# Layer norm, feature attention and soft mixture of experts on one core: Stack's copy on ScalarE, evacuations and slot copies moved in rows, prologue with gamma as a column and x of row 1 later

## What was changed

ScalarE copies the third part of `stack` (before: VectorE). In a row VectorE takes slot norms before clip 2, the q/k norms between `evac_a` 0 and 1, and the scaling of x after `evac_a` 2 and 3; ScalarE takes `evac_b` 0 before the exponential of clip 3. The high half of the context lies in `x01` and no longer in `x23` (but for the last row). In the prologue gamma is multiplied in as a column at the turned embeddings, identity and zeros are made earlier and partly on VectorE, the load of Wqkv is issued by ScalarE's queue, and x of row 1 is scaled, turned and multiplied inside row 0.

```diff
 # context of the upper heads: home
-            if g == 1:
-                return x23
-            return x01 if is_row(b, B - 1) else p_s
+            if g == 1 and not is_row(b, B - 1):
+                return x01[:, 1, 0:256].rearrange("p (j t) -> p j t", j=TILES)
+            if g == 1:
+                return x23[:, :, 384:512]
+            return (x01 if is_row(b, B - 1) else p_s)[:, :, 384:512]
...
 # SyncE, loads of the prologue
-            sp.dma_start(wqkv_f[:, :], Wqkv).then_inc(d_qkv, 16)
-            spread(gs_bc, gamma_slot, C).then_inc(d_gs, 16)
-            spread(gx_bc, gamma_x, C).then_inc(d_gs, 16)
+            for dst, src in ((gx_col, gamma_x), (gs_col, gamma_slot)):
+                sp.dma_start(dst[:, :], src.rearrange("(a n) -> a n", n=1)).then_inc(d_gs, 16)
...
 # GpSimd: prologue
+            pool.memset(ident[:, :], 1.0).then_inc(pool_id, 1)
+            pool.wait_ge(pool_id, 1)
+            pool.affine_select(out=ident[:, :], in_=ident[:, :], ...).then_inc(pool_id, 1)
             for dst, src in ((node_c, nodes), (weight_c, weights)):
...
-            pool.memset(omega_f[:, :, :], 0.0).then_inc(om_zero, 1)
-            pool.memset(s_sb[:, 0, 0, :], 0.0).then_inc(s_zero, 1)
-            pool.wait_ge(gs_s, 1)
-            pool.wait_ge(d_se, 16)
-            pool.tensor_tensor(se_g[:, :, :], se_rows[:, :, :], gs_rt ..., ALU.mult).then_inc(se_gs, 1)
...
 # GpSimd: row
                     stack_low(pool, b1)
-                    place_v(b1)
                 mask_b(b, 2)
                 mask_b(b, 3)
+                if nxt:
+                    place_v(b1)
...
 # ScalarE: prologue
+            act.dma_start(wqkv_f[:, :], Wqkv).then_inc(d_qkv, 16)
-            nc.scalar.activation(se_hi[:, :], x01[:, 1, :], ACT.Copy).then_inc(se_h, 1)
+            act.wait_ge(gs_s, 1)
+            nc.scalar.activation(se_hi[:, :], x01[:, 1, :], ACT.Copy, scale=g_col[:, 0:1]).then_inc(se_h, 1)
...
 # ScalarE: row
-                if first:
-                    xt_high(b1)
-                else:
+                if not first:
...
                 slots_high(b)
+                if first:
+                    xt_high(b1)
                 feature_exp(b, 2)
+                evac_b(b, 0)
                 feature_exp(b, 3)
-                evac_b(b, 0)
                 evac_b(b, 1)
...
                 evac_b(b, 2)
                 evac_b(b, 3)
+                if nxt:
+                    nc.scalar.activation(stacked(2), parted(), ACT.Copy).then_inc(stcp_ok, 1)
                 nc.scalar.preload_act_table_set(LN_EXP)
                 proc_copy(b, 0)
+                proc_copy(b, 1)
                 feature_exp(b, 4)
-                proc_copy(b, 1)
...
 # VectorE: prologue
+            nc.vector.memset(s_sb[:, 0, 0, :], 0.0).then_inc(s_zero, 1)
+            nc.vector.memset(omega_f[:, :, :], 0.0).then_inc(om_zero, 1)
...
+            nc.vector.scalar_tensor_tensor(g_col[:, :], gs_col[:, :], float(C) ** 0.5, gx_col[:, :], ALU.mult,
+                                           ALU.mult).then_inc(gs_s, 1)
...
+            nc.vector.tensor_tensor(se_n[:, :, :], se_rows[:, :, :], ..., ALU.mult).then_inc(se_ok, 1)
             dve.wait_ge(d_rows, 16)
             qkv_bias(b0)
             squares(dve, b0)
             qk_norms(b0)
-            nc.vector.tensor_tensor(se_n[:, :, :], se_g[:, :, :], ..., ALU.mult).then_inc(se_ok, 1)
...
-            ln_stats(b1)
             dve.wait_ge(se_h, 1)
-            nc.vector.tensor_tensor(se_lo[:, :], x01[:, 1, :], se_hi[:, :].bitcast(F32),
-                                    ALU.subtract).then_inc(se_l, 1)
+            nc.vector.scalar_tensor_tensor(se_lo[:, :], x01[:, 1, :], g_col[:, 0:1], se_hi[:, :].bitcast(F32),
+                                           ALU.mult, ALU.subtract).then_inc(se_l, 1)
             stack_low(dve, b0)
+            ln_stats(b1)
...
-            ln_apply(b1)
...
 # VectorE: row
                 token_maxima(b)
+                slot_maxima(b)
                 if first:
-                    xt_low(b1)
-                slot_maxima(b)
+                    ln_newton(b1)
+                    ln_scale(b1)
...
                 clip(b, 1)
-                clip(b, 2)
                 slots_norm(b, 0)
                 slots_norm(b, 1)
+                clip(b, 2)
                 clip(b, 3)
-                if nxt:
+                if nxt and not first:
                     qkv_bias(b1)
                 slots_low(b)
+                if first:
+                    xt_low(b1)
                 evac_a(b, 0)
+                if first:
+                    qkv_bias(b1)
+                if nxt:
+                    qk_norms(b1)
                 evac_a(b, 1)
                 if nxt:
-                    qk_norms(b1)
                     qk_newton(b1)
                 if nxt2:
-                    ln_apply(b2)
-                if nxt:
-                    stack_again(b1)
+                    ln_newton(b2)
                 evac_a(b, 2)
                 evac_a(b, 3)
+                if nxt2:
+                    ln_scale(b2)
...
 # TensorE: waits and order
-                    if nxt:
-                        after(pe, qkvs_ok, count(b, 1, 3))
-                    else:
-                        after(pe, ec_ok, count(b, 1, 2))
+                    after(pe, slv_ok, count(b, 2, 4))
...
-            def hidden(b, first, half):
+            def hidden(b, first, nxt, half):
...
-                elif not first:
-                    after(pe, cs_ok, count(b, 2, 0))
+                elif nxt:
+                    after(pe, qkvs_ok, count(b, 1, 2))
                 else:
-                    pe.wait_ge(qkvs_ok, 2)
+                    after(pe, ec_ok, count(b, 1, 1))
                 for m in (2 * half, 2 * half + 1):
+                    if m == 1 and not first:
+                        after(pe, cs_ok, count(b, 2, 0))
...
-            pe.wait_ge(pool_id, 5)
+            pe.wait_ge(pool_id, 2)
...
-                if nxt:
+                if nxt and not first:
                     qkv_product(b1)
                 slots_transposed(b)
+                if first:
+                    transposes(b1)
                 scores(b, 0)
                 scores(b, 1)
+                if first:
+                    qkv_product(b1)
                 if not first:
-                    lump_high(bp, nxt, False)
+                    lump_high(bp, False)
```

More of the change, by code:

```diff
@@ L118, in build @@
         bout_bc = sb("bout_bc", [128, 128])
-        gx_bc = sb("gx_bc", [128, 128])
         gx_col = sb("gx_col", [128, 1])
-        gs_bc = sb("gs_bc", [128, 128])
-        gs_rt = sb("gs_rt", [128, 128])
+        gs_col = sb("gs_col", [128, 1])
+        g_col = sb("g_col", [128, 1])
         se_rows = sb("se_rows", [128, NCH, 128])
-        se_g = sb("se_g", [128, NCH, 128])
         se_n = sb("se_n", [128, NCH, 128])
@@ L194, in build @@
         d_col = sem("d_col")
-        se_gs = sem("se_gs")
         d_se = sem("d_se")
@@ L382, in _ @@
             sp.dma_start(w1_f[:, :], w1).then_inc(d_w1, 16)
-            sp.dma_start(gx_col[:, :], gamma_x.rearrange("(a n) -> a n", n=1)).then_inc(d_w1, 16)
             sp.dma_start(w2_sb[:, :, :], w2.rearrange("(c p) d -> p c d", p=128)).then_inc(d_late, 16)
@@ L409, in _ @@
         def _(pool):
+            pool.memset(ident[:, :], 1.0).then_inc(pool_id, 1)
+            pool.wait_ge(pool_id, 1)
+            pool.affine_select(out=ident[:, :], in_=ident[:, :], compare_op=ALU.is_equal, fill=0.0, base=0,
+                               pattern=[[-1, 128]], channel_multiplier=1).then_inc(pool_id, 1)
             for dst, src in ((node_c, nodes), (weight_c, weights)):
@@ L414, in _ @@
                                    ).then_inc(d_col, 16)
-            pool.memset(omega_f[:, :, :], 0.0).then_inc(om_zero, 1)
             pool.memset(stack[:, :, :, :, :, 3, :].rearrange("p j k g u d -> p (j k g u) d"), 0.0).then_inc(st_zero, 1)
-            pool.memset(ident[:, :], 1.0).then_inc(pool_id, 1)
             pool.memset(causal[:, :], 1.0).then_inc(pool_id, 1)
-            pool.wait_ge(pool_id, 2)
-            pool.affine_select(out=ident[:, :], in_=ident[:, :], compare_op=ALU.is_equal, fill=0.0, base=0,
-                               pattern=[[-1, 128]], channel_multiplier=1).then_inc(pool_id, 1)
+            pool.wait_ge(pool_id, 3)
             for o in (0, 256):
@@ L427, in _ @@
             pool.wait_ge(pool_id, 4)
-            pool.memset(s_sb[:, 0, 0, :], 0.0).then_inc(s_zero, 1)
[L429 to L432, removed]
+            pool.memset(causal[0:64, 320:384], 0.0).then_inc(pool_id, 1)
+            pool.memset(causal[64:128, 256:320], 1.0).then_inc(pool_id, 1)
+            pool.wait_ge(pool_id, 6)
             pool.tensor_scalar(neg_ident[:, :], ident[:, :], -1.0, None, ALU.mult).then_inc(pool_id, 1)
@@ L496, in _ @@
             place_v((0, 0))
-            pool.wait_ge(d_w1, 32)
+            pool.wait_ge(d_w1, 16)
+            pool.wait_ge(d_gs, 32)
```

(71 more changed lines are left out.)

8 lines of the change are left out of this document (removed).

## The program it belongs to

```python
xn = layernorm(x)                                    # x: 16 x 256 x 128
x = x + attn(xn) + ffn(xn)

# attn: 16 heads of 8, R = 2 nodes, M = 32 features per node, running sums = causal attention
q, k, v = split(xn @ Wqkv + bqkv)
feat(t) = exp(clip((t / |t|) @ omega[r] * sqrt(2 s_r) - s_r, -20, 20)) * sqrt(weight_r / M)
S   = feat(q) @ feat(k).T, causal
ctx = (S @ v) / max(S @ 1, 1e-6)
attn = ctx @ Wout + bout

# ffn: soft mixture of experts, 8 experts x 64 slots = 512 slots
xr  = rms_norm(xn, gamma_x)                          # t / |t| * sqrt(128) * gamma
se  = rms_norm(slot_embeds, gamma_slot)              # 512 x 128
logits = xr @ se.T                                   # 256 x 512
dispatch = softmax over the tokens, combine = softmax over the 512 slots
slots = dispatch.T @ xr ; h = gelu(slots @ w1) ; processed = h @ w2
ffn = combine @ processed
```

## Baseline

| | |
|---|---|
| time, median of 3 (lowest, highest) | 471.46 us (470.74, 471.81) |
| the profiled execution: own time, span | 468.73 us, 467.0 us |
| granted TensorE clock, mean | 0.998 |
| TensorE matmul busy | 435.5 us (93%) |
| VectorE busy | 373.7 us (80%) |
| ScalarE busy | 314.7 us (67%) |
| GpSimd busy | 196.6 us (42%) |

### Profiler output for the unedited kernel

How to read it: one execution, slowest core, us unless ns; L and a number is a source line. 1 busy time by engine, 2 the same in 40 slices (tenths; PEclk the granted TensorE clock), 3 DMA queues, 4 the chain that set the end, 5 groups by cost and what they waited for, 6 DMA issues and landing times.

```text
span 467.0 us, 15993 instructions
## 1 busy us (share of the span) xinstructions
PE 435.5 (93%) x5708; PEld 359.3 (77%) x5708; DVE 373.7 (80%) x949; ACT 314.7 (67%) x577; POOL 196.6 (42%) x286
## 2 busy tenths in 40 slices
PE   2578999999999999999999999999999999999993
PEld 1357878788877878888788888788887878888782
DVE  4888788888888789887978888887988889677462
ACT  1638675767767576776767667686766768676761
POOL 6645354334435334443533443353334335334220
PEclk9999999999999999999999999999999999999999
DMA  3231002020200202020010202011020201102000
GB/s 94 63 67 36 20 8 58 15 53 19 47 22 10 46 11 52 16 45 22 18 38 11 56 11 45 22 25 31 11 56 11 45 11 34 24 4 58 1 10 15
DMA packets 45387, 14.50 MB, mean 31 GB/s; under 512 B 35216, under 2 KB 45200, under 8 KB 45360
## 3 DMA queue, kind: packets, MB, share of 16 engines
q1 hardware_dynamic: 44800, 13.87, 14.0%
q10 hardware_dynamic: 432, 0.26, 0.2%
q0 software_dynamic: 128, 0.01, 0.1%
HBM read 3.57 MB, written 2.10 MB: 12 GB/s over the span
## 4 chain that ended last, share of the span: by engine, by line
PE 68%; DVE 22%; issue 5%; ACT 2%; POOL 1%; DVEq 1%; POOLq 0%
PE x L964 11%; PE p_s L1015 8%; PE x L1172 7%; PE x L1184 6%; PE p_t L1015 6%; DVE arg L773 6%; PE p_s L1027 5%; PE x L1163 4%; PE x L1027 3%; PE x L1106 3%; DVE slot_v L828 3%; PE p_s L1000 2%; PE x L1141 2%; DVE s_sb L779 2%; PE x L1117 2%
## 5 line engine op out<-in xcount | busy, mean ns | idle before, releaser
L472 POOL TENSOR_TENSOR s_sb<-s_sb,causal 128x256 f32<-128x256 f32 x96 | 68.1, 730 | 112.4 <-ACT s_sb L566 110.4
L561 ACT ACTIVATE feat<-arg,f_bias 128x512 f32<-128x512 f32 x128 | 87.8, 717 | 0.2
L773 DVE TENSOR_SCALAR arg<-p_s,f_low,f_high 128x512 f32<-128x512 f32 x64 | 48.8, 803 | 13.5 <-PE p_s L1000 13.5
L1015 PEld LDWEIGHTS p_s<-feat 64*64 64x64 f32 x1024 | 38.6, 132 | 18.2 <-issue 16.6
L773 DVE TENSOR_SCALAR arg<-p_t,f_low,f_high 128x512 f32<-128x512 f32 x64 | 49.9, 800 | 0.0
L316 POOL TENSOR_TENSOR qk_sq<-qkv 128x512 f32<-128x512 f32 x15 | 15.6, 1040 | 81.2 <-DVE qkv L750 81.2
L1015 PE MATMUL p_s<-feat 64*64 64x256 f32 (+3 forms) x1024 | 49.5, 309 | 0.0
L1015 PE MATMUL p_t<-feat 64*64 64x256 f32 (+3 forms) x1024 | 46.1, 296 | 0.0
L466 POOL TENSOR_TENSOR s_sb<-s_sb,causal 128x512 f32<-128x512 f32 x30 | 37.5, 1272 | 16.8 <-ACT s_sb L572 16.8
L1015 PEld LDWEIGHTS p_t<-feat 64*64 64x64 f32 x1024 | 41.6, 133 | 1.5
L1133 PEld LDWEIGHTS x<-xg,disp 128*128 128x128 f32 x256 | 29.8, 191 | 7.9 <-ACT disp L588 7.9
(11 more groups left out here) (159 smaller groups left out, 1029.2 us busy)
## 6 DMA issues: line engine op xcount, KB each, us to landing
out_dram<-out_sb SPq DMA_DIRECT2D x32, 64.0 KB, 2.2
xin<-in_L_attn_x_dram SPq DMA_DIRECT2D x31, 64.0 KB, 2.4
se_rows<-n_L_ffn_slot_embeds_dram SPq DMA_DIRECT2D x1, 256.0 KB, 5.7
w_f<-in_L_ffn_w_dram SPq DMA_DIRECT2D x1, 256.0 KB, 3.0
w_sb<-in_L_ffn_w_dram SPq DMA_DIRECT2D x1, 256.0 KB, 3.0
stack_t<-stack SPq DMA_TRANSPOSE x16, 4.3
bqkv_bc<-in_L_attn_bqkv_dram ACTq DMA_DIRECT2D x1, 192.0 KB, 5.3
wqkv_f<-in_L_attn_Wqkv_dram SPq DMA_DIRECT2D x1, 192.0 KB, 4.1
```

The source lines that it names most:

```text
L472: pool.tensor_tensor(v, v, m, ALU.mult).then_inc(mb_ok, 1)
L561: nc.scalar.activation(feat[:, p % 4, :], arg[:, p % 4, :], ACT.Exp, bias=f_bias[:, 0:1]).then_inc(fe_ok, 1)
L773: nc.vector.tensor_scalar(arg[:, p % 4, :], bank, f_low[:, 0:1], f_high[:, 0:1], ALU.max, ALU.min).then_inc(cl_ok, 1)
L1015: mm = nc.tensor.matmul(dst[rows:rows + 64, u, o:o + hi - lo], f[:, T + keys:T + keys + 64], f[:, lo:hi], start=True, stop=True, skip_grou ...
```

## Timing with the edit

The kernel now needs 1.6% less time.

| | before | changed |
|---|---|---|
| time, median of 4 (lowest, highest) | 471.1 us (469.67, 471.81) | 463.13 us (461.9, 464.41) |
| ratio of the times, 95% interval | | 0.9835 (0.9806 to 0.9863) |
| profiled execution: own time, span | 468.73, 467.0 us | 461.9, 460.2 us |
| first marker (x of row 2 turned, in row 0) | 47.74 us | 47.23 us |
| first marker to last (x of row 15 turned, in row 13) | 351.78 us | 345.43 us |

The kernel is 8.0 us faster in the medians, 1.65% with an interval of 1.4 to 1.9%; the two profiled spans differ by 6.8 us. The marker is the start of the transposes that turn x of a later row on TensorE, which stand once in every row, so that the distance of two markers is one row.

The account below looks back on a forecast made before the run. The prediction took TensorE to bound a row (busy 26.60 of 27.15 us) and the prologue to be a chain of latencies. From 471.5 us it took 7 us for 14 rows and 3.5 us for the prologue: 461 us, range 456 to 467.

Parts of the forecast that it names:

- TensorE is the bound of a row, and taking work off VectorE pays only where TensorE waits: Inside a row: TensorE busy 26.60 of 27.15 us, VectorE 23.01; work taken off VectorE pays only where TensorE waits for it.
- Two waits, for the slot norms and for evacuations 2 and 3, nearly vanish: Turned slots (7.2 us over 14 rows) and projections 2 and 3 (8.7 and 4.1 us): both waits should nearly vanish.
- 0.5 us a row, 7 us in all: Rows: matmuls in the pipeline cover part of both waits, so the gain is 0.5 us a row, 7 us for 14 rows.
- ScalarE's copy of about 0.6 us fits into its slack: ScalarE, just ahead of its table load: the copy of about 0.6 us fits where it waited 1.4 us for TensorE.
- The prologue gives 3.5 us net, since row 0 gives back only some 2 us through the later q/k/v product of row 1: Prologue: row 0's x turned 3.5 us sooner, 1.9 us scaling removed; row 0's GELU some 2 us later; 3.5 us net.
- The slower side: ScalarE's copy, context in x01 and later masks cost 0.5 us a row, row 0 returns prologue's gain: 478 us; slower, chance 0.06.
- The sum: Whole kernel: 471.5 - 7 (rows) - 3.5 (prologue) = 461 us, 456 to 467; chance of faster 0.90.

## Review

### Why the prediction was right on the rows and wrong on the prologue

**The cause of the result.** The change made the kernel 8.0 us faster in the medians (471.1 to 463.13 us) and 6.8 us in the profiled spans, of which 6.35 us lie in the rows, and the gain of the rows is one wait. In every row the third and fourth projections of the attention features reuse the PSUM banks of two score tiles, and must wait until VectorE and ScalarE have evacuated these. VectorE did a copy of the stack (1.06 us) and the scaling of the next x with its factors (about 1.0 us) just ahead of its evacuations, which ended at 258.70 and 259.16 us in the row looked at, while TensorE was ready for the projections at about 258.65. With the copy moved to ScalarE alone the old kernel took 462.64 us and its row 26.55 us in place of 27.11; with the scaling moved behind the evacuations alone 464.4 us, row 26.55; with both put back in the changed kernel 470.37 us (1.0005 of the old kernel's time, 0.9983 to 1.0026), row 27.18. Each move took more off VectorE's stretch than the wait of about half a microsecond, so either removes it and the second adds nothing. All else in the change, the new prologue too, adds nothing that these times can tell: the old kernel with the copy moved alone is as fast as the changed one. The 1.8 us between the two single moves (464.4 and 462.64) do not come from the rows, which are equal: in their traces 1.3 us lie ahead of the first marker, where the slower one has a stretch at the lower clock from 29.5 to 32.9 us, and 0.7 us behind the last.

**TensorE is the bound of a row, and taking work off VectorE pays only where TensorE waits.** Right. VectorE's busy time in a row did not fall at all (23.01 to 23.10 us); TensorE's idle time did, from 0.55 to 0.12 us.

**Two waits, for the slot norms and for evacuations 2 and 3, nearly vanish.** Half right. Over 14 rows the weight load's wait for slot norms fell from 7.2 to 0.9 us, and those ahead of the projections from 8.7 to 5.3 and from 4.1 to nothing. Only the second place was worth time. The clippings of projections 2 and 3 (clip 2 and clip 3) now both stand behind the slot norms, and the second score tile needs the bank that clip 3 reads: scores 0 start 0.36 us sooner in the row and scores 1 follow 0.24 us later behind them. With clip 2 put back in its old place the kernel took 462.47 us, with a row of 26.54 us: nothing lost.

**0.5 us a row, 7 us in all.** Right in size: 6.35 us between the first and last marker, 0.49 us for each of 13 rows. But it was taken as the sum of two waits, and it is that of one. TensorE's idle time was a good bound here: 27.15 - 26.60 is 0.55 us, less than the sum of the listed waits of the weight loads, 1.4 us a row for these two places, which overlap matmuls still in the pipeline.

**ScalarE's copy of about 0.6 us fits into its slack.** Right, at 0.65 us and with little left: ScalarE waited 1.4 us for TensorE ahead of the first copy of the processed slots, and waits 0.19 us there now.

**The prologue gives 3.5 us net, since row 0 gives back only some 2 us through the later q/k/v product of row 1.** This is the step that failed: x of row 2 was turned at 47.74 us before and at 47.23 after, so 0.5 us, and even that is within what traces of one prologue differ by (with the new one, row 0's logits are turned at 21.14, 21.32 and 21.95 us in three traces). The start of the term was right: x of row 0 is turned 3.8 us sooner (11.02 to 7.26), and row 0's logits 6.0 us sooner (27.14 to 21.14). The give-back was 5.5 us and not 2. The path that the forecast named, row 1's product, bias, squares, norms and roots, which now starts behind the turned slots and ends ahead of the GELU, cost 2.6 us: from turned slots to GELU it is 9.0 us, against 6.4 before, and the lead was 0.6 us at the GELU (40.38 to 39.79). What it had at nothing is the 2.8 us lost ahead of that, from the logits to the turned slots, where a lead of 3.2 us is left (33.97 to 30.80). Two causes lie in this stretch. From 18.1 to 30.8 us the granted clock was 0.60, the logits took 1.97 us to turn (1.09 before) and the slot sums 3.40 (2.05). And the Newton steps, scaling and factors of row 1's x, taken out of the prologue, stand on VectorE ahead of the clippings and slot norms that the turned slots wait for. With TensorE kept busy ahead of the logits they took 1.09 us to turn again and the slot sums 2.43, but the turned slots came only 0.7 us sooner, since they now waited 1.5 us for VectorE; the clock fell again later, and the kernel took 463.08 us. How the 2.8 us divide between the two causes is not shown. Putting row 1's x back to its early place took the logits 2.9 us back and cut turned slots to GELU to 6.8 us; the GELU came 0.35 us sooner, and the kernel took 461.94 us. Each of these two repairs alone was worth little or nothing; the two together were not run, so whether the prologue's lead can be kept stays open.

**The slower side.** The forecast's way to 478 us had ScalarE's copy, the context in the bank of the hidden layer and later masks each stalling TensorE. The runs show little of it. Over 14 rows 2.4 us of weight-load waits for the GELU and 2.4 us ahead of the second score tile are new, but both are gone when clip 2 alone goes back to its old place, so they come of the order of clippings and slot norms and not of the three things named. With the copy and the scaling put back a row takes 0.07 us more than in the old kernel; that much, net, is what the rest of the change costs a row. Row 0 did give back nearly all that the prologue won, as this path had it.

**The sum.** The forecast of 461 us (456 to 467) took off 7 us in the rows and 3.5 us in the prologue; the traces show 6.35 and 0.5. That 463.13 us lies only 2 us above it is in part luck: the medians fell 1.2 us more than the profiled spans do, and the rows' gain, the larger term, was the one that held. The medians fell by 8.0 us and the profiled spans by 6.8; the ratio's interval, 6.5 to 9.1 us, holds both (471.1 x (1 - 0.9863) = 6.5, 471.1 x (1 - 0.9806) = 9.1).

### What to carry to other kernels

When an engine off the critical path ends late for a bank that the bounding engine needs, moving any one piece that is longer than the wait gets all of it; test the pieces one at a time, since the rest of a large change may be worth nothing. An instruction that is moved can also change how long its neighbours take: with the scaling gone from ahead of it the copy took 0.29 us and not 1.06. Bound the gain of a stretch by its length minus the bounding engine's busy time, and then ask of every wait removed which wait stands right behind it: here slot norms first only changed which reader of a bank was last. A shorter prologue is worth what is left of it at the first point where TensorE is bound without gaps, so follow the lead stage by stage to there, on every engine that the moved work lands on, before it is counted; and a lead read from one trace wants a second trace of the same prologue beside it.

### What the runs showed of the hardware

**The copy's 1.06 us was mostly time beside a GpSimd instruction that started ahead of it.** The same copy of 128x512 f16 on VectorE took 0.28 to 0.29 us in 3 of its 15 instances (rows 0, 1 and 14) and 1.06 to 1.10 us in the other 12. The query on the copy's line in the kernel before (shortest, median and longest in ns):

```profile
L820 DVE COPY stack<-stack x15: 279/1067/1101, 42.2 to 419.2; 128x512 f16<-128x512 f16 x15
```

The same in the kernel with only the scaling moved:

```profile
L822 DVE COPY stack<-stack x15: 294/294/296, 43.3 to 413.8; 128x512 f16<-128x512 f16 x15
```

In the row from 236.89 us of the kernel before it ran from 257.17 to 258.23 while GpSimd's subtraction on the stack ran from 256.92 to 258.08, so it ended just behind it; in all 12 long instances the subtraction had started over 0.2 us ahead. In the 3 short ones, and in all 15 with the scaling moved, the copy started ahead of the subtraction or within 0.02 us of it. In the changed kernel the scaling of x, 0.61 us before, takes 1.56 us (253.70 to 255.26) beside the same subtraction (253.32 to 254.49) and GpSimd's next instruction: the wait stayed on VectorE with another instruction, and did no harm because the evacuations were already past. This is in the main why VectorE's busy time did not fall. The Trainium skill, GPSIMD Engine Reference, section Specifications, lists GpSimd's SBUF interfaces as shared with VectorE, with contention for VectorE instructions in a 2-port mode or with two SBUF inputs; the trace agrees that the two get in each other's way, with 0.28 and 1.07 us for one instruction, while the mode of the copy is seen in no run here.

**The clock in the head is not the same from run to run.** In the kernel before, the q/k/v product of row 0 ran at 0.52 us a matmul, and all from 24.7 us on at full speed. In the kernel with only the scaling moved, whose prologue is the same, this product ran at 0.34 us, as in the rows at 2.4 GHz; its granted clock was at the lower level from 15.8 to 22.7 us (0.51) and once more from 29.5 to 32.9 us (0.50), where the kernel before ran at full speed. (The record of the granted clock reads 1.00 in the head of the kernel before although the product's durations there are longer, with starts 0.32 us apart against 0.17 to 0.18, a ratio like that of the turned logits at a granted clock of 0.5 and of 1, 1.97 to 1.09; so they are taken for the lower level, 1.2 GHz.) The granted clock in tenths, one digit for a fortieth of the span, from the changed kernel's page:

```profile
PEclk9879999999999999999999999999999999999998
```

The same from the page of the kernel with more products of zeros:

```profile
PEclk9988999999999999999999999999999999999998
```

The four profiled kernels with the new prologue and the gap of TensorE ahead of row 0's logits (15.6 to 18.1 us in the changed one) all turned these logits at the lower level, 1.97 to 1.98 us; the one without the gap took 1.09, and its clock fell at 23.6 us, behind them. The Trainium skill, TensorE: Matmul & The Clock Gate, section Part 1: The HAM clock gate (the "warmup" mystery), states that the clock follows how busy TensorE has been lately and that the point of the change differs between runs of one kernel; these traces agree, with the same product at 0.52 us and at 0.34 us under one and the same prologue.
